# Small VectorE operations given to ScalarE and GpSimd, two more key tiles in three fp32r passes, and a shorter warm-up, in an attention and mixture-of-experts kernel

## The edit

- The first two key tiles of eight stay float32, and the other six take three fp32r passes. Their high part is copied out by ScalarE and their low part made by VectorE, as before, but 768 columns wide and no longer 512. The transposes of a tile now wait until both halves of the tile before have been read.
- The maximum with the shift of the query is made by two ScalarE operations on 128 x 1 and no longer by one VectorE operation.
- The logits' scaling and bias move from VectorE to GpSimd. So do the copy of the row addresses and the token numbers, which GpSimd now makes with an iota.
- The gates are worked out with fewer VectorE operations: the softmax's sum enters only through the lower clip.
- Warm-up matmuls go from 10 and 6 to 8 and 3.

```diff
-    KH = KT // 2
+    KF = KT // 4
+    KR = KT - KF
...
-            x_hi = [sb1(f"x_hi{i}", [P, KH, D], F32R) for i in range(2)]
-            x_lo = [sb1(f"x_lo{i}", [P, KH, D], F32R) for i in range(2)]
-            pT = [[sb1(f"pT{i}_{h}", [P, KH, CW], F32R if h else F32) for h in range(2)] for i in range(2)]
-            pT_lo = [sb1(f"pT_lo{i}", [P, KH, CW], F32R) for i in range(2)]
+            x_hi = [sb1(f"x_hi{i}", [P, KR, D], F32R) for i in range(2)]
+            x_lo = [sb1(f"x_lo{i}", [P, KR, D], F32R) for i in range(2)]
+            pT = [[sb1(f"pT{i}_{h}", [P, KR if h else KF, CW], F32R if h else F32) for h in range(2)] for i in range(2)]
+            pT_lo = [sb1(f"pT_lo{i}", [P, KR, CW], F32R) for i in range(2)]
             raw_max = sb1("raw_max", [P, 2])
+            biased_max = sb1("biased_max", [P, 2])
...
+        def turned_keys(h):
+            return range(KF, KT) if h else range(0, KF)
+
+        def turned_half(h):
+            cols = turned[:].rearrange("p b c -> p (b c)")
+            return cols[:, turned_keys(h)[0] * P:(turned_keys(h)[-1] + 1) * P].rearrange("p (k q) -> p k q", q=P)
 
         in_bank = scores[0][:, 0, :]
         hidden_banks = (scores[0][:, 1, :], scores[1][:, 0, :], scores[1][:, 1, :])
...
             def scale(C):
                 c = C % 2
-                pool.wait_ge(var_ready, C + 1)
+                pool.wait_ge(var_ready, 2 * C + 1)
                 pool.tensor_tensor(rstd[:, c, :], var[:, c, :], minus_half[:], ALU.pow).then_inc(rstd_ready, 1)
                 pool.wait_ge(rstd_ready, 2 * C + 1)
+                pool.wait_ge(var_ready, 2 * C + 2)
                 pool.tensor_tensor(shift[:, c, :], minus_mean[:, c, :], rstd[:, c, :], ALU.mult).then_inc(rstd_ready, 1)
+
+                wait(pool, mask_ready, C)
+                pool.tensor_tensor(logits[:, :, 0:E], summed[:, :, D:DE],
+                                   rstd[:, c, :].rearrange("p (t a) -> p t a", a=1).to_broadcast([P, CHUNK, E]),
+                                   ALU.mult).then_inc(logits_ready, 1)
+                pool.wait_ge(logits_ready, 2 * C + 1)
+                pool.tensor_tensor(logits[:, :, 0:E], logits[:, :, 0:E],
+                                   br_bc[:].rearrange("p (a e) -> p a e", a=1).to_broadcast([P, CHUNK, E]),
+                                   ALU.add).then_inc(logits_ready, 1)
 
...
             def low_inputs(n):
                 pool.wait_ge(x_hi_ready, n + 1)
-                pool.tensor_tensor(x_lo[n % 2][:], x_tok[n][:, KH:KT, :], x_hi[n % 2][:].bitcast(F32),
+                pool.tensor_tensor(x_lo[n % 2][:], x_tok[n][:, KF:KT, :], x_hi[n % 2][:].bitcast(F32),
                                    ALU.subtract).then_inc(x_lo_ready, 1)
 
+            def addresses(C):
+
+                b, n, c = rows_buffer(C), C // 2, C % 2
+                pool.wait_ge(x1_ready, C + 1)
+                pool.iota(x1[b][:, :, TOKEN:TOKEN + 1].bitcast(I32), [[1, CHUNK], [0, 1]], base=n * S + CHUNK * c,
+                          channel_multiplier=TILES).then_inc(addresses_ready, 1)
+                pool.wait_ge(place_ready, C + 1)
+                if b == c:
+
+                    for s in range(2):
+                        wait(pool, scattered[s][c], 16 * CHUNK * (C // 2))
+                pool.tensor_copy(place[b][:], place_f[:]).then_inc(addresses_ready, 1)
+                pool.tensor_copy(x1[b][:, :, PLACE:PLACE + 1].bitcast(U32), place_f[:, :, 1:2])\
+                    .then_inc(addresses_ready, 1)
+
             def scatter(C, s, tiles=range(CHUNK)):
-                pool.wait_ge(place_ready, C + 1)
+                pool.wait_ge(gates_ready, C + 1)
...
             scale(B)
+            addresses(B - 1)
             scatter(B - 1, 0)
             scale(A)
+            addresses(B)
             scatter(B, 0)
+            addresses(A)
             scatter(A, 0)
             scatter(B - 2, 1, range(1, CHUNK))
...
             def turn(s):
 
                 pe.wait_ge(probs_ready, s + 1)
+                wait(pe, pT_ready[0], s)
+                wait(pe, pT_ready[1], s)
                 for h in range(2):
-                    wait(pe, pT_ready[h], s)
                     for t in range(4):
                         k = 4 * h + t
...
                         pe.wait_ge(setup_dve, SETUP_DVE)
                     wait(pe, attnT_copied, C)
                 for k in (2 * r, 2 * r + 1):
-                    h, i = k // KH, k % KH
+                    h, i = (1, k - KF) if k >= KF else (0, k)
                     ends = dict(start=(k == 0), stop=(k == KT - 1))
...
                 r = j % CHUNK
-                if r == 3:
+                if r == 3 or C < 2:
                     return
...
             pe.wait_ge(warm_ready, 1)
-            for _ in range(10):
+            for _ in range(8):
                 pe.matmul(scores[1][:, 0, :], warm_rows[:, 0:P], warm_rows[:], start=True, stop=True)
             products_setup(0)
-            for _ in range(6):
+            for _ in range(3):
                 pe.matmul(scores[1][:, 0, :], warm_rows[:, 0:P], warm_rows[:], start=True, stop=True)
...
                 act.wait_ge(x_in[n], 16)
                 wait(act, values_ready, 2 * (n - 2) + 2)
-                act.copy(x_hi[n % 2][:], x_tok[n][:, KH:KT, :]).then_inc(x_hi_ready, 1)
+                act.copy(x_hi[n % 2][:], x_tok[n][:, KF:KT, :]).then_inc(x_hi_ready, 1)
 
             def exponent(s):
-                z = s % (2 * TILES)
+
+
+                n, j, b, z = s // TILES, s % TILES, s % 2, s % (2 * TILES)
+                added = shift_q[n % 2][:, j:j + 1]
+                act.wait_ge(shift_ready, n + 1)
                 act.wait_ge(max_ready, s + 1)
+                act.activation(biased_max[:, b:b + 1], raw_max[:, b:b + 1], ACT.Identity, bias=added,
+                               scale=-1.0).then_inc(bias_made, 1)
+                act.wait_ge(bias_made, 2 * s + 1)
+                act.activation(minus_max[:, b:b + 1], biased_max[:, b:b + 1], ACT.Identity, bias=added,
+                               scale=-1.0).then_inc(bias_made, 1)
                 wait(act, turned_ready, 2 * (s - 1))
+                act.wait_ge(bias_made, 2 * s + 2)
                 act.activation(probs[s % 2][:], scores[s % 2][:].rearrange("p a b -> p (a b)"), ACT.Exp,
                                bias=minus_max[:, s % 2:s % 2 + 1],
                                accum_out=total[:, z:z + 1]).then_inc(probs_ready, 1)
...
                 for h in range(2):
                     act.wait_ge(turned_ready, 2 * s + h + 1)
-                    act.copy(pT[c][h][:, :, r * P:(r + 1) * P], turned[:, h, :].rearrange("p (k q) -> p k q", k=KH))\
+                    act.copy(pT[c][h][:, :, r * P:(r + 1) * P], turned_half(h))\
                         .then_inc(pT_hi_ready if h else pT_ready[0], 1)
...
                     dve.wait_ge(proj_taken, PROJECTIONS * (n + 1))
-                    then(dve.tensor_scalar(shift_q[p][:], xw[p][:, :, E], key_shift[:, 0:1], None, ALU.add))
+                    wait(dve, probs_ready, TILES * (n - 1))
+                    dve.tensor_scalar(shift_q[p][:], xw[p][:, :, E], key_shift[:, 0:1], None,
+                                      ALU.add).then_inc(shift_ready, 1)
 
...
                     wait(dve, values_ready, C - 1)
                 dve.wait_ge(pT_hi_ready, s + 1)
                 dve.tensor_tensor(pT_lo[c][:, :, r * P:(r + 1) * P],
-                                  turned[:, 1, :].rearrange("p (k q) -> p k q", k=KH),
+                                  turned_half(1),
                                   pT[c][1][:, :, r * P:(r + 1) * P].bitcast(F32),
                                   ALU.subtract).then_inc(pT_ready[1], 1)
 
             def maximum(s):
-
-
-                n, j, b = s // TILES, s % TILES, s % 2
+                b = s % 2
                 dve.wait_ge(scores_ready, s + 1)
-                then(dve.tensor_reduce(raw_max[:, b:b + 1], scores[b][:], AX.XY, ALU.max, negate=True))
-                sync()
-                dve.scalar_tensor_tensor(out=minus_max[:, b:b + 1], in0=raw_max[:, b:b + 1],
-                                         scalar=shift_q[n % 2][:, j:j + 1], in1=shift_q[n % 2][:, j:j + 1],
-                                         op0=ALU.subtract, op1=ALU.add).then_inc(max_ready, 1)
+                dve.tensor_reduce(raw_max[:, b:b + 1], scores[b][:], AX.XY, ALU.max,
+                                  negate=True).then_inc(max_ready, 1)
...
                     wait(dve, x1_ready, C)
+                    wait(dve, logits_ready, 2 * C)
                 dve.wait_ge(attn_ready, 2 * C + a + 1)
                 for i in range(2):
                     t = 2 * a + i
...
                 sync()
                 for t in range(CHUNK):
-                    then(dve.bn_aggr(mean_var[:, 0, t, :], stats[:, 0, t, :]))
+                    then(dve.bn_aggr(mean_var[:, c, t, :], stats[:, 0, t, :]))
                 sync()
```

(122 more changed lines are left out.)

## The program it belongs to

```python
q = einsum('bsd,ed->bse', x, w_q) + b_q          # k, v alike
scores = einsum('bqd,bkd->bqk', q, k) * scaling
attn = softmax(scores)
out = einsum('bqk,bkd->bqd', attn, v)
x = _layernorm(x + einsum('bsd,ed->bse', out, w_out) + b_out)
...
logits = x_flat @ Wr + br
topk_w, topk_idx = top_k(softmax(logits), 2)
topk_w = topk_w / clip(sum(topk_w), 1e-09)
h = gelu(_layernorm(einsum('nc,ech->neh', x_flat, W1) + b1, g1, be1))
expert_out = einsum('neh,eho->neo', h, W2) + b2
y = sum(take_along_axis(expert_out, topk_idx) * topk_w)
x = _layernorm(x + y)
```

## Baseline

| what | value |
|---|---|
| median of 3 runs (lowest to highest) | 606.63 us (605.0 to 854.67) |
| profiled execution, its own time | 605.89 us |
| its span in the profile | 604.1 us |
| TensorE (PE) busy | 502.7 us, 83% |
| VectorE (DVE) busy | 457.8 us, 76% |
| ScalarE (ACT) busy | 360.4 us, 60% |
| GpSimd (POOL) busy | 337.1 us, 56% |
| mean granted TensorE clock | 0.915 |

### Profiler output for the unedited kernel

The page is one execution under the profiler, slowest core; times in us unless marked ns, Lnnn a source line. Parts: engine busy times, 40 slices in busy tenths (PEclk is TensorE's granted clock), DMA queues, the critical chain, the costliest instruction groups (busy, mean ns, idle before and its releaser), DMA issues.

```text
span 604.1 us, 12425 instructions
## 1 busy us (share of the span) xinstructions
PE 502.7 (83%) x3016; PEld 389.1 (64%) x3016; DVE 457.8 (76%) x2249; ACT 360.4 (60%) x868; POOL 337.1 (56%) x370
## 2 busy tenths in 40 slices
PE   9699999999999999999985569979888178877730
PEld 6577786777867877778763248868666166756530
DVE  4778888888888888888989448957766188888880
ACT  3567887676666675676652116757665077777730
POOL 1020236565465654665666762777777437767775
PEclk9999999999999999999998669989999678897755
DMA  6800000110001000110001564554332145455310
GB/s 173 263 9 2 1 8 30 37 33 23 24 32 38 28 22 24 37 38 22 28 32 34 131 153 116 150 151 131 100 100 61 34 115 150 137 141 149 102 42 0
DMA packets 54676, 43.83 MB, mean 73 GB/s; under 512 B 10825, under 2 KB 48409, under 8 KB 54608
## 3 DMA queue, kind: packets, MB, share of 16 engines
q1 hardware_dynamic: 44240, 25.44, 16.1%
q0 software_dynamic: 9216, 17.07, 8.7%
q10 hardware_dynamic: 1152, 0.54, 0.4%
HBM read 22.73 MB, written 22.35 MB: 75 GB/s over the span
## 4 chain that ended last, share of the span: by engine, by line
PE 51%; DVE 12%; issue 11%; SPq 9%; POOL 7%; DMA 4%; ACT 3%; ACTq 1%; POOLq 0%; DVEq 0%
PE value_sum L572 9%; PE turned L552 8%; POOL partial_rows L459 5%; PE scores L472 4%; PE scores L474 4%; PE scores L473 4%; SPq L349 4%; SPq L356 3%; DMA partial_rows<-row_out,row_in 3%; PE work L581 3%; PE scores L711 2%; POOL out_dram L459 2%; DVE raw_max L991 2%; PE value_sum L472 2%; PE value_sum L474 2%
## 5 line engine op out<-in xcount | busy, mean ns | idle before, releaser
L423 POOL DMA_INDIRECT routed_rows<-x,place x128 | 124.2, 970 | 62.2 <-issue 34.5
L459 POOL DMA_INDIRECT out_dram<-row_out,row_in x80 | 78.6, 983 | 44.7 <-issue 24.0
L459 POOL DMA_INDIRECT partial_rows<-row_out,row_in x80 | 78.6, 983 | 37.9 <-issue 21.0
L775 ACT ACTIVATE probs<-scores,minus_max 128x1024 f32<-128x1024 f32 x64 | 71.6, 1119 | 29.9 <-DVE minus_max L993 29.6
L991 DVE TENSOR_REDUCE raw_max<-scores 128x1 f32<-128x1024 f32 x64 | 78.1, 1220 | 11.9 <-PE scores L474 11.6
L786 ACT COPY pT<-turned 128x512 f32<-128x512 f32 x64 | 37.4, 584 | 69.5 <-PE turned L552 69.0
L893 ACT ACTIVATE actT<-turned,g_cols 128x128 f32<-128x128 f32 x160 | 60.2, 456 | 29.9 <-PE turned L725 28.2
L552 PE MATMUL turned<-ident,probs 128*128 128x128 f32 x512 | 66.6, 273 | 3.7 <-ACT probs L775 3.7
L552 PEld LDWEIGHTS turned<-ident,probs 128*128 128x128 f32 x512 | 59.1, 141 | 13.6 <-ACT probs L775 6.5
L397 POOL TENSOR_TENSOR rstd<-var,minus_half 128x4 f32<-128x4 f32 x16 | 16.6, 1040 | 84.9 <-DVE var L1023 84.9
L883 ACT ACTIVATE normed<-scores,row_rstd 128x128 f32<-128x128 f32 x160 | 45.4, 371 | 30.7 <-DVE row_rstd L1292 30.7
(11 more groups left out here) (231 smaller groups left out, 1170.8 us busy)
## 6 DMA issues: line engine op xcount, KB each, us to landing
row_in<-routed_rows SPq DMA_DIRECT2D x160, 66.0 KB
partial_in<-partial_rows SPq DMA_DIRECT2D x80, 64.0 KB
x_tok<-in_L_attn_x_dram SPq DMA_DIRECT2D x8, 512.0 KB, 4.4
routed_rows<-x,place POOLq DMA_INDIRECT x128, 2.3
routed_rows<-pad_row SPq DMA_DIRECT2D x24, 66.0 KB, 3.3
partial_rows<-row_out,row_in POOLq DMA_INDIRECT x80
out_dram<-row_out,row_in POOLq DMA_INDIRECT x80
partial_rows<-pad_row SPq DMA_DIRECT2D x16, 64.0 KB
```

What stands on the lines that cost most here:

```text
L423: pool.indirect_dma_start(routed[s], bass.IndirectOffsetOnAxis(ap=place[rows_buffer(C)][:, t, s:s + 1], axis=0), x1[rows_buffer(C)][:, t, ...
L459: pool.indirect_dma_start(target, bass.IndirectOffsetOnAxis(ap=index, axis=0), row_out[g % OUT_BUFFERS][:, t, :], None, bounds_check=size ...
L775: act.activation(probs[s % 2][:], scores[s % 2][:].rearrange("p a b -> p (a b)"), ACT.Exp, bias=minus_max[:, s % 2:s % 2 + 1], accum_out=t ...
```

## On the chip

The kernel now needs 2.2% more time.

The changed kernel takes 619.77 us (median of 6 runs, 618.57 to 621.12) against 606.66 us for the kernel before (median of 6 runs). The ratio is 1.0222, with a 95% interval of 1.02 to 1.0245. It is 2.2% slower. One of the six executions of the kernel before took 854.67 us and does not enter the ratio. The forecast was 598.5 us, 591 to 606, so both the size and the side were wrong.

What follows compares the result with a forecast made beforehand. The prediction took TensorE to bound the first stage, with the second stage unchanged. Its terms summed to -5.4 - 1.6 - 1.5 = -8.5 us, of which it kept 8: 598.5 us, range 591 to 606.

Steps and rivals of the forecast that it cites:

- Two more key tiles in three passes: First stage, two tiles in each of 16 chunks: float32 1.72 us becomes 0.69 us per three passes, 5.4 us less in all.
- only what leaves TensorE there shortens it: First stage: TensorE, busy 214.9 of 220 us, bounds it, so only work taken off TensorE shortens it.
- The maximum on ScalarE: Path from maximum to exponential: two ScalarE operations add perhaps 0.3 us, hidden by TensorE's other 4 us of work per tile.
- The logits on GpSimd: First stage: work taken off VectorE is off the path; gates and logits lose about 1.2 us of VectorE per chunk.
- slower case: GpSimd delivers logits late, stalling VectorE and transposes 1 us per chunk; 620 us; chance 0.05 of slower by over 2%.
- The passage: Between the stages: GpSimd some 2 us more against VectorE's shorter tail; padding of 4.11 us ends the wait; counted as zero.
- The warm-up: Before the first stage, wholly on the chain: five matmuls fewer, 0.9 + 0.7 = 1.6 us less.
- Lighter VectorE: Last chunks, where VectorE is nearly as loaded as TensorE: slightly lighter VectorE may give 1 to 2 us, summed as 1.5.

## Looking back

### Why the prediction was wrong

**The main cause.** The change lengthened two latency chains of the attention loop that had next to no slack, and TensorE, the busiest engine, came to wait for both. One chain goes through VectorE: the low part of the transposed probabilities, now 768 columns and 0.95 us for 0.69 us, stands ahead of the next batch's projection, whose PSUM bank TensorE needs (and ScalarE's copy ahead of it takes 0.80 us for 0.59 us). The other goes through ScalarE and GpSimd to the exponential. Four kernels separate them (medians, us):

| | maximum and logits as before | moved to ScalarE and GpSimd |
|---|---|---|
| four key tiles in three passes, as before | 599.0 | 606.6 |
| six key tiles in three passes | 606.6 | 619.8 |

The wider split costs 7.6 us alone and the two moves 7.5 us alone. Together they cost 20.7 us: the last 5.6 us come only when both are there. The intervals of the four ratios, taken together, leave about 3 us either way on these 5.6 us, an estimate. The profiles agree: from the first tile's transposes to the last tile's the four take 292.0, 298.4, 298.4 and 310.2 us, 5.4 us more than the two costs add up to. All four have the rest of the change.

**Two more key tiles in three passes: forecast 5.4 us less, measured 7.6 us more.** The size of the pass was right: two float32 tiles take 1.72 us, two in three passes 1.38 us. In the last batch, where no projection hangs on VectorE, the second and the sixth tile fell from 4.46 us to 4.13 us, the 0.34 us within rounding. In the steady batches these tiles grew, from 5.07 to 5.51 us and from 5.29 to 5.56 us, by 0.44 and 0.27 us. The subtraction grew by 0.27 us, and in the second tile ScalarE's wider copy ahead of it added 0.17 us; the shorter passes only let TensorE reach the wait earlier. The step of the prediction that failed was "only what leaves TensorE there shortens it", drawn from its 214.9 busy us of 220. Busy to 98% told that TensorE hardly waited, not how near the next wait was. In the kernel before, the chain through the subtraction to the projection's low part already took as long as TensorE's own work in these tiles: in every steady batch the product that needs the bank started 0.05 to 0.06 us behind the end of the low part. TensorE's waits there, 40 to 260 us, showed it, in the weight loads of that product:

```profile
PEld work L581 <- DVE xT_lo L943: 4.3, 6, 0.7
...
PEld work L581 <- DVE qT_lo L947: 3.4, 5, 0.7
```

The forecast priced no wait of this kind. With the subtraction and the projection's step exchanged on VectorE in the changed kernel, and no work added or removed, the waits for the projection's low part fell from 11.9 to 4.7 us and the time from 619.8 to 616.3 us. That shows that the order on VectorE costs time by itself. Only 3.5 us came back, since the waits for the probabilities rose by 4.1 us in the same stretch, which is the other chain.

**The maximum on ScalarE: forecast as hidden, measured 10.4 us (8.4 by the ratios to the kernel before, measured beside each).** The forecast had the lengthening (0.3 us; it is 0.60 for 0.23 us, in series) and said that TensorE's other 4 us of work per tile hide it. It compared one latency with one tile's work and left out that ScalarE does its work in program order: a later exponential makes everything behind it late. In the changed kernel the copy of attnT stands behind the exponential and a wider copy of x. TensorE starts the first tile's product late by it, and this tile takes 5.00 us for 4.46 us. With the one VectorE operation put back it takes 4.47 us, and the kernel 609.4 us. (With four key tiles in three passes and so a narrower copy of x, the tile takes 4.73 us.) In the first batch, where no product fills TensorE, the pair cost 2.8 us (34.50 against 31.69 us with it undone).

**The logits on GpSimd: forecast as off the path, measured 7.0 us (6.2 by the ratios).** The forecast's slower case had GpSimd deliver the logits late, so that VectorE stalled, and gave 620 us with a chance of 0.05. That its number was met is luck. Up to 330 us VectorE never waited for the logits in the changed kernel; it did only behind the last tiles, 2.9 us in two waits. What the trace shows is another path. GpSimd's block of elementwise work got longer (0.6 us of logits, and x_lo 1.84 us for 1.30 us) and reaches into VectorE's gates, where an operation of 0.15 us is held for up to 1.85 us. The next maximum comes late, and the fourth tile takes 4.75 us for 4.36 us. With the logits back on VectorE it takes 4.36 us again. But in the steady batches the held operation costs TensorE something only when the pair on ScalarE is there too. With the maximum alone back on VectorE and the logits still on GpSimd it is held for 1.68 us there, and the fourth tile takes 4.35 us. With both back an operation there is held for 1.77 us, the tile takes 4.36 us, and the logits are worth 2.8 us and no longer 7.0 us, of which 1.7 us lie in the passage. In the last batch the holding costs without the pair too: with the maximum back that fourth tile takes 5.68 us, where the kernel before has 4.53 us. No run took the holding away by itself. Signs of it were in the trace of before, where the product of picks and ranks (rank_k) took 0.28 us in some chunks and up to 0.86 us in others. In the last batch of the changed kernel such a delay ended in a wait of 2.05 us, and the granted clock fell behind it:

```profile
302.00:310.00 8.00, 7.54 (x43) 5.61 (x40) 7.96 (x19) 5.73 (x13) 5.93 (x11) 1.00 0.00 0
310.00:315.00 5.00, 3.30 (x11) 2.13 (x12) 3.98 (x18) 4.17 (x10) 3.78 (x5) 0.74 0.12 41
```

(busy time by stretch of the changed kernel; the third number from the end is the granted clock, 1.00 for 2.4 GHz; 0.74 is a mean over times at 2.4 and at 1.2 GHz). Four records of the product took 3.17 us and not 1.72 us. The two tiles took 5.92 and 6.22 us, where the kernel before has 4.53 and 4.52.

**The passage: forecast as zero.** It took 37.3 us for 36.8. The forecast's 2 us more of GpSimd are the most that shows: the three kernels with the logits back on VectorE have 35.2 to 35.3 us, the four others with them on GpSimd 35.9 to 37.3 us. The rest of the change gives back 1.5 us here. The forecast had the padding end this wait; it is now the last scattered rows that do.

**The warm-up: forecast 1.6 us, right in this profile.** The first low part of x starts at 7.07 us and not 8.73. But the first transposes came only 1.06 us earlier: from that low part to them it takes 9.0 us for 8.4, and 8.5 us in kernels that have the maximum back on VectorE. In the other six kernels with the shorter warm-up the low part starts at 6.6 to 7.9 us; in some of them the last three warm-up matmuls take 0.65 us and in others 1.3 us. So part of the good match is luck.

**Lighter VectorE: forecast 1.5 us, mostly nothing.** With the maximum, the logits and the two key tiles as before, VectorE still has the shorter gates and loses the addresses; the steady batch is 38.4 us as before and the last one 30.08 us for 30.17.

**A term that the forecast left out.** The diff also let TensorE skip the waits of route_step in the first two chunks, where it has nothing to do. In the kernel before, TensorE's waits from 16 to 52 us were these:

```profile
PE turned L552 <- ACT probs L775: 1.8, 2, 1.4
PE value_sum L495 <- DVE xT_lo L943: 1.6, 1, 1.6
PE value_sum L504 <- DVE xT_lo L943: 1.6, 1, 1.6
```

In the changed kernel the two waits of 1.6 us are gone, and those for the probabilities took their place:

```profile
PE turned L590 <- ACT probs L823: 5.6, 6, 2.0
```

With the maximum, the logits and the two key tiles as before, the first batch takes 31.56 us for 34.79. This, the warm-up and the 1.5 us of the passage make most of the 6.9 us by which that kernel (599.0 us) beats the one before; no run took them apart.

**What stays open.** The second stage took 252.3 to 256.9 us in the eight profiles, without a difference in its program and not in the order of the kernels' times; its granted clock goes up and down at different points. So a difference of 2 or 3 us between two totals is not explained by the first stage alone. Which of the joint 5.6 us falls to the first tile, the fourth tile and the last batch was read from the tiles' times and not run by itself.

### What to carry to other kernels

When the busiest engine is full to 98%, a change that also lengthens an operation on a partner engine has to be priced from the chain, not from busy time: add up, tile by tile, what lies between one engine's signal and the bank or buffer it gets back, and set it against the bound engine's own work in between. Program order makes such a chain longer than its own operations, so look at what stands ahead of the releasing operation and what stands behind the delayed one. Moving small operations to an idler engine gains nothing unless the old place was on the path, and on GpSimd they can hold VectorE too, which costs only where the chain behind VectorE has no slack; measure the parts of such a bundle in pairs, since their costs don't add up.

### What the runs showed of the hardware

- VectorE operations on two SBUF inputs stood still while GpSimd ran an elementwise operation: 0.15 us became 1.85 us, ending within 0.03 us of GpSimd's. In the steady batches the longest was 1.30 us with the logits alone back on VectorE, and 0.76 us with the maximum and the four key tiles back as well; outside them single ones reached 1.83 and 1.28 us.
- With the maximum on VectorE the same holding, 1.68 us, left TensorE's fourth tile at 4.35 us in the steady batches, and in the last batch 1.85 us of it came with a tile of 5.68 us.
- A ScalarE operation on 128 x 1 took 0.30 us, one on VectorE 0.22 us; with two in series on ScalarE the exponential starts 0.7 us behind the first one's start (129.83 to 130.55 us in the changed kernel).
- One wait of 2.05 us on TensorE, in an otherwise full loop at clock 1.00, was followed by a stretch at 0.74, and the product in it took 3.17 us for 1.72 us. A wait of 2.02 us ahead of the first tile's transposes, at 16.1 us, was not followed by a lower clock.
